# Cross-attention written over from split bfloat16 operands in full-height products to float32 operands in 32-row tiles

## The chip, the cores and the metric

The kernel runs on one core of a Trainium2 chip, as one launch. The metric is the device time of one execution in microseconds. TensorE (PE) multiplies, with a queue of its own for weight loads (PEld); VectorE (DVE) and ScalarE (ACT) read the products out of PSUM; GpSimd (POOL) works on SBUF alone and issues the indirect DMAs; SyncE (SP) issues the other DMAs. PSUM has eight banks of 512 float32 columns.

## The reference

One block of a gated cross-attention transformer, over 4 batches of 256 positions with 256 features. All inputs and the output are float32.

```
x = x + tanh(g_xattn) * xattn(layernorm(x), ctx, pos)      # 32 heads of 8 features
    q = rope(xn @ Wq, pos);  k, v = split(ctx @ Wkv);  k = rope(k, pos)
    w = softmax(q k^T / sqrt(8));  out = (w v) @ Wout + bout
x = x + tanh(g_ffn) * ffn(layernorm(x))                    # 64 experts, the best 8 of each token
    logits = y @ router_weight^T; each token's row goes to 8 experts (128 slots each)
    h = silu(g) * u of gate_up_proj;  h @ down_proj;  weighted sum of the 8
```

## The kernel before, in words

Every engine has its own instruction list, written by hand, and waits on semaphores. The program has three stages: a start that makes tables and the first batch's q and k, the attention with the routing of the tokens beside it, and the experts.

The attention is a pipeline over 32 items: 4 batches of 8 groups, each group g with 4 heads of all 256 queries. A step of the loop (`step`) issues work for several items at once: the logits of item n, the shifted logits of item n-2, and the product with v of item n-3 (`LAG` = 3).

- q and k are held in bfloat16 parts. Each head has 64 columns (`PARTS`) in `qsp` and `ksp`: six groups of 8 that hold the high, middle and low parts (`PROD` = 48), and two columns for the row maximum. Thus two heads fill the 128 rows of one product. `split_q` on DVE (L925 to 943) and `copy_k` on ACT with `rest_of_k` on POOL make the parts once per batch.
- `t1` (L530) turns four heads of q and k with eight bfloat16 transposes into `psT1`; ACT copies them to `qT` and, block by block, to `kT` (`evac_qk`, L743).
- `logits` (L544) gives q k^T of two heads for 128 queries, one 512-column product at a time into one of two banks `psS`; `row_max` on DVE (L945) takes the maxima of 512 columns, and two small instructions (`store_max`, L953) write the maximum in two parts into `qsp`. `t2` (L551) turns q again, now with its maxima, and `qm` takes the copy.
- `shifted` (L561) gives the transposed logits less the maximum, 256 columns at a time, in two banks `psST`; ACT takes the exponent of 512 columns (`expo`, L751) into `probs`.
- `pv` (L573) multiplies by v: eight products of 256 float32 columns, each into 32 rows of `psO`, so that four heads lie side by side in the array's columns. A constant column of v gives the sum of the weights. `evac_ot`, `ot` and `norm` turn and scale the result.

The projections (`ctxT`, `xnT`, `q`, `kv0`, `kv1` of the next batch; `attnT`, `wout`, `ynT`, `logit`, `rank` of the batch before) share one bank, `psX`, and stand in the steps where the table `SLOT` (L300) puts them. DVE's side work stands in `BESIDE` (L1093). POOL turns q and k by the rope tables (`turn`, L353), and sends each batch's rows to their expert slots with 16 indirect DMAs (`scatter`, L1324). The last batch's routing stands behind the last item, as does its scatter; `root(B)` is put ahead of the last three scatters of the batch before (L1346).

The experts begin once all scatters have landed (SP waits at L436). Per expert PE transposes 128 slots, multiplies, transposes, multiplies; the terms are scattered to HBM and summed at the end.

## Time and profile before

| | |
|---|---|
| median of 3 runs | 404.86 us (403.02 to 404.94) |
| the profiled execution, its own time | 404.36 us |
| its span, first to last instruction | 402.5 us |
| mean granted clock of TensorE | 0.885 of 2.4 GHz |
| busy in the span: PE, DVE, ACT, POOL | 282.1, 248.9, 220.9, 194.6 us |
| the first logits start, the last logits start | 29.6 us, 217.2 us |
| the last item is scaled | 228.7 us |
| the experts start, their terms have landed | 274.1 us, 373.7 us |

A row of a busy engine gives its busy time, its number of instructions, the mean of one in ns, and the idle time just before it with what ended that. A float32 product is two MATMUL instructions, each with a weight load; the ends of matmuls are modelled, and some of their records can be missing. A product's duration holds its passage through the array as well, so the rate of a row of products is read from start to start.

### The profile page before, as it was taken

How to read it: one execution, taken by the hardware profiler on the slowest of the kernel's cores; microseconds unless marked ns; L12 is line 12 of the kernel's file. 1: busy time of each engine (PE TensorE's matmuls, PEld its weight loads, DVE VectorE, ACT ScalarE, POOL GpSimd, SP SyncE). 2: the span in 40 equal slices, each digit the busy share in tenths (PEclk: the TensorE clock that was granted, in tenths of full speed). 3: DMA queues.
4: the chain of work that ended last, by engine and by line, in shares of the span. 5: the costliest groups of instructions: out<-in, count | busy, mean ns of one | idle time of the engine just before them, and what ended most of it. 6: DMA issues, size and time to landing. Idle time of an engine off the chain costs nothing. (4 is left out here: it accounts for less than half of the span.)

```text
span 402.5 us, 7907 instructions
## 1 busy us (share of the span) xinstructions
PE 282.1 (70%) x2088; PEld 196.4 (49%) x2110; DVE 248.9 (62%) x680; ACT 220.9 (55%) x485; POOL 194.6 (48%) x218
## 2 busy tenths in 40 slices
PE   4629788997889958889988712007999999996000
PEld 1315344654446534445654312006999999994000
DVE  5559967679887649688679124003666666663397
ACT  2547859887898855789888502001555555553000
POOL 6683721046125795127701773760666666667000
PEclk9999969999999997899999965556999999999555
DMA  7999999800007998304400327848999877733796
GB/s 205 373 401 381 281 214 220 219 2 1 2 2 235 343 343 257 125 0 150 150 16 2 130 107 226 283 171 286 312 360 387 276 236 229 228 129 107 311 424 216
DMA packets 54156, 83.95 MB, mean 209 GB/s; under 512 B 5730, under 2 KB 48075, under 8 KB 53104
## 3 DMA queue, kind: packets, MB, share of 16 engines
q1 hardware_dynamic: 46960, 64.44, 50.4%
q0 software_dynamic: 7168, 19.17, 12.9%
q8 instruction: 13, 0.21, 0.2%
q14 instruction: 15, 0.12, 0.1%
HBM read 42.41 MB, written 42.99 MB: 212 GB/s over the span
## 5 line engine op out<-in xcount | busy, mean ns | idle before, releaser
L950 DVE TENSOR_REDUCE nmax<-psS 128x2 f32<-128x512 f32 x128 | 83.7, 683 | 20.5 <-PE psS L548 12.5
L1384 POOL DMA_INDIRECT terms<-ye,xe x64 | 62.2, 972 | 40.0 <-issue 37.3
L756 ACT ACTIVATE probs<-psST 128x512 f32<-128x512 f32 x128 | 70.7, 599 | 11.6 <-PE psST L568 10.7
L1348 POOL DMA_INDIRECT slots<-rows,idx x48 | 47.3, 986 | 20.6 <-issue 16.1
L677 PE MATMUL psST<-wgu,xeT 128*128 (+1 forms) x256 | 53.9, 334 | 0.1
L568 PE MATMUL psST<-qm,kT 128*128 128x256 bf16 x256 | 46.2, 283 | 7.4 <-DVE nmax L950 4.9
L860 ACT ACTIVATE sg<-psST 128x96 f32<-128x96 f32 x64 | 16.1, 251 | 53.8 <-PE psST L677 53.8
L670 PE MATMUL psS<-identf,xe 128*128 128x128 f32 x128 | 25.7, 284 | 28.2 <-DMA xe<-slots 28.2
L548 PE MATMUL psS<-kT,qT 128*128 128x512 bf16 x106 | 38.4, 396 | 9.9 <-DVE nmax L950 9.1
L1187 DVE COPY xeT<-psS 128x256 f32<-128x256 f32 x64 | 27.2, 424 | 28.6 <-PE psS L670 26.2
L866 ACT ACTIVATE ye<-psT,xe 128x256 f32<-128x256 f32 x64 | 30.4, 475 | 22.0 <-PE psT L689 21.9
L677 PEld LDWEIGHTS psST<-wgu,xeT 128*128 128x128 f32 x256 | 41.6, 196 | 0.6 <-DVE xeT L1187 0.5
L670 PEld LDWEIGHTS psS<-identf,xe 128*128 128x128 f32 x128 | 24.8, 196 | 31.6 <-issue 28.4
L689 PE MATMUL psT<-wd,hT 96*128 (+1 forms) x128 | 38.2, 381 | 0.0
L1192 DVE TENSOR_TENSOR hsb<-psST,sg 128x96 f32<-128x96 f32 x64 | 16.5, 258 | 34.6 <-ACT sg L860 34.6
L747 ACT COPY kT<-psT 64x512 bf16<-64x512 bf16 x64 | 37.2, 581 | 0.4
L581 PE MATMUL psO<-probs,vaug 128*32 128x256 f32 x512 | 36.0, 401 | 0.7 <-ACT probs L756 0.7
L568 PEld LDWEIGHTS psST<-qm,kT 128*128 128x128 bf16 x256 | 22.4, 100 | 25.4 <-ACT probs L756 12.7
L1225 DVE TENSOR_TENSOR fin<-fin 128x1024 f32<-128x1024 f32 (+2 forms) x24 | 18.1, 778 | 11.6 <-DMA fin<-terms 10.7
L548 PEld LDWEIGHTS psS<-kT,qT 128*128 128x128 bf16 x128 | 11.4, 98 | 26.6 <-DVE nmax L950 25.7
L745 ACT COPY qT<-psT 128x512 bf16<-128x512 bf16 x32 | 18.9, 592 | 8.1 <-PE psT L540 7.9
L540 PE MATMUL psT<-identb,qsp 128*128 128x128 bf16 x128 | 14.5, 229 | 10.2 <-DVE qsp L943 7.6
(165 smaller groups left out, 497.4 us busy)
## 6 DMA issues: line engine op xcount, KB each, us to landing
slots<-zrow SPq DMA_DIRECT2D x1, 12288.0 KB, 37.3
xe<-slots SPq DMA_DIRECT2D x64, 192.0 KB, 3.8
wgu<-in_L_ffn_gate_up_proj SPq DMA_DIRECT2D x24, 384.0 KB, 6.0
terms<-zrow SPq DMA_DIRECT2D x8, 1024.0 KB
fin<-terms SPq DMA_DIRECT2D x8, 1024.0 KB, 11.9
wd<-in_L_ffn_down_proj SPq DMA_DIRECT2D x4, 1536.0 KB, 24.3
wgu<-in_L_ffn_gate_up_proj SPq DMA_DIRECT2D x2, 1536.0 KB, 13.6
terms<-ye,xe POOLq DMA_INDIRECT x64, 3.3
```

Source lines behind the costliest of these rows:

```text
L548: pe.matmul(psS[t][:], qT[:, g % 4, ct * N + t * P:ct * N + (t + 1) * P], kT[:, g % 4, ct, :], start=True, stop=True).then_inc(s_full, 1)
L568: last = pe.matmul(psST[h][:, kc * N:(kc + 1) * N], kT[:, g % 4, ct, h * N + kc * P:h * N + (kc + 1) * P], qm[:, g % 2, ct * N:(ct + 1) * ...
L581: last = pe.matmul(psO[32 * j:32 * j + 32, 0:N], vaug[:, kc, (4 * g + j) * VCOLS:(4 * g + j + 1) * VCOLS], probs[:, g % 2, (2 * j + kc) * ...
L670: last = pe.transpose(bank_xT[par][:, c * C:(c + 1) * C], xe[:, r, c:D:DC], identf[:])
L677: last = pe.matmul(bank_gu[par][:, 0:I2], xeT[:, par, c * C:(c + 1) * C], wgu[:, e, c * I2:(c + 1) * I2], start=(c == 0), stop=(c == DC - 1))
L689: pe.matmul(bank_y[par][:, 0:D], hT[0:I, par, :], wd[0:I, e, :], start=True, stop=True).then_inc(y_full, 1)
L747: last = act.copy(kT[64 * h:64 * h + 64, slot, :, h * N:(h + 1) * N], psT1[64 * h:64 * h + 64, 2 * N:4 * N].rearrange("p (c n) -> p c n", ...
L756: act.activation(probs[:, g % 2, j * 2 * N:(j + 1) * 2 * N], psST[j % 2][:], ACT.Exp, scale=SCALE).then_inc(exp_done, 1)
L866: act.activation(ye[:, r % YES, :], bank_y[r % 2][:, 0:D], ACT.Copy, scale=xe[:, r, bass.ds(D + e, 1)]).then_inc(ye_ready, 1)
L950: dve.tensor_reduce(nmax[:, g % 2, t, 2 * ct:2 * ct + 2], psS[t][:].rearrange("p (h k) -> p h k", h=2), AX.X, ALU.max, negate=True).then_i ...
L1348: pool.indirect_dma_start(out=slots, out_offset=bass.IndirectOffsetOnAxis(ap=idx[:, t, k:k + 1], axis=0), in_=there[:, t, :], in_offset=No ...
L1384: pool.indirect_dma_start(out=terms, out_offset=bass.IndirectOffsetOnAxis(ap=xe[:, e % RING, ID + e:ID + e + 1].bitcast(U32), axis=0), in_ ...
```

## The change

The attention's operands are float32 now, and the bfloat16 parts are gone.

- A head has 16 columns (`HROWS`) in `qp` and `kp`: 8 features, one for the maximum (in `kp` a 1), and zeros. Two heads fill 32 rows, and eight heads (an octet, two items) fill 128 after a transpose. `kbd` holds k twice, each copy with one head of every pair set to zero by `parity`, so that one 32-row product serves two heads without mixing them.
- `logits` are 32-row products of 512 columns. The two of a call (`PAIR`) lie in neighbouring row groups and write two banks; an even item uses rows 0 to 63 of the array, an odd one rows 64 to 127 (`quad_rows`). `shifted` is likewise in 32-row products, of 256 columns, for the item three steps back (`AHEAD_ST`), which lies in the other half of the rows; `pv` is for the item four steps back.
- `row_max` takes 1024 columns at a time (four heads), and writes the negative maxima straight into `qp`; `expo` takes 1024 columns. Each of `psS[0]`, `psS[1]` and `psST` is one tile of two banks.
- `t1`, `t2`, `psT1`, `psT2`, `qT`, `kT`, `qm`, `split_q`, `copy_k`, `rest_of_k` and `store_max` are gone. In their place stand jobs on `psX`: `TT` (every second item: the maxima's q of one octet and the plain q of the octet two on), and `KK` (every fourth item: k of two octets, followed by four copies on ACT).
- The loops over batches are written out, `rows`, `idx`, `attn` and `vaug` have two buffers, a batch's routing comes one batch later in the pipeline, and POOL clears the maxima (`clear_maxima`). `root` of the last batch stands after nine of the 16 scatters of the batch before it.
- The experts' code is as it was; its banks have other names.

```diff
-PARTS = 64
-PROD = 48
-MAXROWS = 50
+HROWS = 16
 VCOLS = 32
-LAG = 3
+PAIR = 2
+AHEAD_ST = 3
+AHEAD_PV = 4
...
-        qsp = sb("qsp", [P, 2 * TB * H * PARTS], BF16)
-        ksp = sb("ksp", [P, 2 * TB * H * PARTS], BF16)
+        qp = sb("qp", [P, 2, TB, H * HROWS], F32)
+        kp = sb("kp", [P, 2, TB, H * HROWS], F32)
         probs = sb("probs", [P, 2, 4 * 2 * N], F32)
-        vaug = sb("vaug", [P, TB, H * VCOLS], F32)
-
-
-        qT = sb("qT", [P, 4, 2 * N], BF16)
-        kT = sb("kT", [P, 4, 2, 2 * N], BF16)
-        qm = sb("qm", [P, 2, 2 * N], BF16)
+        vaug = sb("vaug", [P, 2, TB, H * VCOLS], F32)
+
+
+        qq = sb("qq", [P, 2, 2 * N], F32)
+        kbd = sb("kbd", [P, 4, 2, N], F32)
         ksb = sb("ksb", [P, TB * D], F32)
+        ctxall = sb("ctxall", [P, NT, CD], F32)
         assert top[0] <= end_of_weights, (top[0], end_of_weights)
         top[0] = end_of_weights
...
-        psT1 = psum("psT1", [P, 4 * N], BF16)
-        psT2 = psum("psT2", [P, 4 * N], BF16)
-        psS = [psum(f"psS{i}", [P, 2 * N], F32) for i in range(2)]
-        psST = [psum(f"psST{i}", [P, 2 * N], F32) for i in range(2)]
+        psS = [psum(f"psS{i}", [P, 4 * N], F32) for i in range(TB)]
+        psST = psum("psST", [P, 4 * N], F32)
         psO = psum("psO", [P, 2 * N], F32)
         psX = psum("psX", [P, 2 * N], F32)
         ps_ot = psO[:, N:2 * N]
-        bank_xT = [psS[0], psS[1]]
-        bank_gu = [psST[0], psST[1]]
+        bank_xT = [psS[0][:, 0:2 * N], psS[0][:, 2 * N:4 * N]]
...
+        STEPS = ITEMS + AHEAD_PV
...
+        def quad_rows(n, i):
+
+            r = PAIR * (n % OCT) + i
+            return slice(32 * r, 32 * r + 32)
...
+                elif name == "TT":
+                    pe.wait_ge(max_done, 4 * (b + 1))
+                    first, then = divmod(b, 4), divmod(b + 2, 4)
+                    for t in range(TB):
+                        last = pe.transpose(psX[:, t * P:(t + 1) * P],
+                                            qp[:, first[0] % 2, t, first[1] * P:(first[1] + 1) * P], identf[:])
+                    if then[0] < B:
+                        pe.wait_ge(q_rot, then[0] + 1)
+                        for t in range(TB):
+                            last = pe.transpose(psX[:, N + t * P:N + (t + 1) * P],
...
+            def logits(n, t):
+
+                o = n // OCT
+                if n % OCT == 0 and t == 0:
+                    pe.wait_ge(psx_free, use[("TT", o - 2) if o > 1 else ("QQ", 0)] + 1)
+                    pe.wait_ge(psx_free, use["KK", o // 2] + 1)
+                need(pe, max_done, 2 * n + t - 1)
+                for i in range(PAIR):
+                    mine = quad_rows(n, i)
+                    pe.matmul(psS[t][:, i * 2 * N:(i + 1) * 2 * N], qq[mine, o % 2, N + t * P:N + (t + 1) * P],
+                              kbd[mine, o % 4, :, :].rearrange("p h k -> p (h k)"), start=True, stop=True).then_inc(s_full, 1)
+
+            def shifted(n, h):
+
+                o = n // OCT
+                if n % OCT == 0 and h == 0:
+                    pe.wait_ge(psx_free, use["TT", o] + 1)
+                need(pe, exp_done, 2 * n + h)
+                for kc in range(TB):
+                    for i in range(PAIR):
+                        mine = quad_rows(n, i)
+                        here = i * 2 * N + kc * N
+                        ins = pe.matmul(psST[:, here:here + N], kbd[mine, o % 4, h, kc * P:(kc + 1) * P],
+                                        qq[mine, o % 2, 0:N], start=True, stop=True)
+                        if kc == TB - 1:
+                            ins.then_inc(st_full, 1)
+
...
+            def step(n):
+                new, mid, old = item(n, 0), item(n, AHEAD_ST), item(n, AHEAD_PV)
+                if new is not None:
+                    logits(new, 0)
+                if mid is not None:
+                    shifted(mid, 0)
+                if old is not None:
+                    pv(old)
+                for job in first_jobs(n):
+                    do(*job)
+                if new is not None:
+                    logits(new, 1)
+                if mid is not None:
+                    shifted(mid, 1)
+                if old is not None:
+                    ot(old)
+                for job in second_jobs(n):
+                    do(*job)
...
+                elif name == "KK":
+                    act.wait_ge(parity_ready, 1)
+                    for o in range(2):
+                        for h in range(2):
+                            last = act.activation(kbd[:, 2 * (b % 2) + o, h, :], psX[:, o * N:(o + 1) * N], ACT.Copy,
+                                                  scale=parity[:, h:h + 1])
+                    last.then_inc(psx_free, 1)
...
+            def expo(n, h):
+                act.wait_ge(st_full, 2 * (2 * n + h + 1))
+                if h == 0:
+
+                    need(act, pv_done, n - 1)
+                act.activation(probs[:, n % 2, h * 4 * N:(h + 1) * 4 * N], psST[:], ACT.Exp, scale=SCALE).then_inc(exp_done, 1)
...
-            def split_q(b, part):
-
-                to, v, left = parts_of(qsp, b), by_head(qsb), by_head(rest)
-                if part == 0:
-                    dve.wait_ge(q_rot, b + 1)
...
+            def row_max(n, t):
+
+                b, g = divmod(n, G)
+                dve.wait_ge(s_full, 2 * (2 * n + t + 1))
+                dve.tensor_reduce(qp[:, b % 2, t, :].rearrange("p (h r) -> p h r", r=HROWS)[:, 4 * g:4 * g + 4, HD],
+                                  psS[t][:].rearrange("p (h k) -> p h k", h=4), AX.X, ALU.max,
                                   negate=True).then_inc(max_done, 1)
...
-            def store_max(b, g, part):
...
+            def clear_maxima(b):
+
+                hold(pool, psx_full, use["TT", 4 * b - 5] + 1)
+                pool.memset(padded(qp, b)[:, :, HD:HD + 1], 0.0).then_inc(q_cleared, 1)
...
+            for b in range(B):
+                if b + 1 < B:
+                    if b >= 1:
+                        clear_maxima(b + 1)
+                    rotate(b + 1, "q")
+                if b == 2:
+                    pool.wait_ge(slots_filled, 16)
+                if b >= 2:
...
```

PE's list, in the first batch, from one `ot` to the next, before. L540 is `t1`, L548 `logits`, L557 `t2`, L568 `shifted`, L581 `pv`, L591 `ot`; "x2" counts instructions in a row.

```order
-L591 MATMUL psO<-identf,otsb 128x128 x2
-L540 MATMUL psT<-identb,qsp 128x128 x4
-L540 MATMUL psT<-identb,ksp 128x128 x4
-L548 MATMUL psS<-kT,qT 128x512 x2
-L557 MATMUL psT<-identb,qsp 128x128 x4
-L548 MATMUL psS<-kT,qT 128x512
-L568 MATMUL psST<-qm,kT 128x256 x2
-L548 MATMUL psS<-kT,qT 128x512
-L568 MATMUL psST<-qm,kT 128x256 x2
-L581 MATMUL psO<-probs,vaug 32x256 x8
-L568 MATMUL psST<-qm,kT 128x256 x4
```

The same engine in two steps after the change. L537 is `logits`, L550 `shifted`, L565 `pv`, L495 `KK`, L574 `ot`, L472 `kv`, L483 and L488 `TT`.

```order
+L537 MATMUL psS<-kbd,qq 128x512 x2
+L550 MATMUL psST<-qq,kbd 128x256 x4
+L565 MATMUL psO<-probs,vaug 32x256 x8
+L495 MATMUL psX<-identf,kp 128x128 x4
+L537 MATMUL psS<-kbd,qq 128x512 x2
+L550 MATMUL psST<-qq,kbd 128x256 x4
+L574 MATMUL psO<-identf,otsb 128x128 x2
+L472 MATMUL psX<-wkv,ctxT 128x512
+L537 MATMUL psS<-kbd,qq 128x512 x2
+L550 MATMUL psST<-qq,kbd 128x256 x4
+L565 MATMUL psO<-probs,vaug 32x256 x8
+L483 MATMUL psX<-identf,qp 128x128 x2
```

The twelve bfloat16 transposes of a step are gone. The products of `logits` are as many columns in all as before, four of 512, and so are those of `shifted`, eight of 256; each is float32 now, and a call of `logits` stands directly ahead of a call of `shifted`, twice in a step.

DVE's list around the split of q in the first batch, before. L950 is `row_max`, L978 the copy to `qm`, L960 and L963 `store_max`, L931 to L941 `split_q`, L970 and L972 `norm`.

```order
-L978 COPY qm<-psT 128x512
-L950 TENSOR_REDUCE nmax<-psS 128x2 x2
-L960 CAST qsp<-nmax 128x2x4
-L931 COPY qsp<-zeros 128x64x2
-L932 CAST qsp<-qsb 128x64x24
-L963 TENSOR_TENSOR qsp<-nmax,qsp 128x2x4
-L970 RECIPROCAL rden<-psO 128x8
-L972 TENSOR_TENSOR attn<-psO,rden 128x2x32
-L939 TENSOR_TENSOR rest<-qsb,qsp 128x512
```

And steps of DVE after the change, with a part of the routing (L872, L877: the residual and its statistics).

```order
+L848 TENSOR_REDUCE qp<-psS 128x4 x2
+L857 RECIPROCAL rden<-psO 128x8
+L859 TENSOR_TENSOR attn<-psO,rden 128x2x32
+L872 SCALAR_TENSOR_TENSOR xall<-psX,gates,xall 128x512
+L848 TENSOR_REDUCE qp<-psS 128x4
+L877 BN_STATS stat_71<-xall 128x6 x2
+L848 TENSOR_REDUCE qp<-psS 128x4
+L857 RECIPROCAL rden<-psO 128x8
```

DVE has two maxima and the two instructions of `norm` in a step, and nothing in its list in the attention waits for POOL's turned q any more.

## Rows read from the trace of the kernel before

**Rows 1.** Busy time by engine in two stretches; PEclk, DMA share, GB/s.

```profile
29.60:217.20 187.60, 160.24 (x1352) 93.38 (x1372) 144.49 (x365) 150.96 (x310) 77.47 (x78) 0.95 0.54 159
274.10:373.70 99.60, 94.35 (x576) 87.33 (x576) 55.70 (x192) 46.48 (x128) 62.22 (x64) 0.96 0.76 255
```

**Rows 2.** A timeline between 131 and 133 us: start, duration.

```profile
131.24 1.07 PE L581 MATMUL psO<-probs,vaug 128*32 128x256 f32 x16
```

**Rows 3.** The lines of `q`, `kv` and `pv`: min/median/max in ns.

```profile
L493 PEld LDWEIGHTS psX<-wq,xT x32: 186/190/337, 14.0 to 133.5; 128*128 128x128 f32 x32
L493 PE MATMUL psX<-wq,xT x32: 379/379/767, 14.0 to 133.7; 128*128 128x256 f32 x32
...
L497 PE MATMUL psX<-wkv,ctxT x16: 592/595/1222, 5.9 to 141.0; 128*128 128x512 f32 x16
...
L581 PEld LDWEIGHTS psO<-probs,vaug x512: 106/110/178, 44.3 to 226.7; 128*32 128x32 f32 x171
```

**Rows 4.** The timeline, four transposes and four instructions of `q`.

```profile
127.23 0.66 PE L485 MATMUL psX<-identf,xn 128*128 128x128 f32 x4
...
133.08 1.03 PE L493 MATMUL psX<-wq,xT 128*128 128x256 f32 x4
```

**Rows 5.** The costliest groups by line and form, DVE and ACT.

```profile
L950 DVE TENSOR_REDUCE nmax<-psS 128x2 f32<-128x512 f32 x128 | 83.7, 683 | 20.5 <-PE psS L548 12.5 <-remote 7.8
L756 ACT ACTIVATE probs<-psST 128x512 f32<-128x512 f32 x128 | 70.7, 599 | 11.6 <-PE psST L568 10.7
L866 ACT ACTIVATE ye<-psT,xe 128x256 f32<-128x256 f32 x64 | 30.4, 475 | 22.0 <-PE psT L689 21.9
L1225 DVE TENSOR_TENSOR fin<-fin 128x1024 f32<-128x1024 f32 x8 | 9.8, 1221 | 10.7 <-DMA fin<-terms 10.7
L779 ACT CAST ksp<-rt 128x1024 bf16<-128x1024 f32 (+1 forms) x4 | 4.2, 1056 | 1.9 <-POOL rt L1274 1.9
```

**Rows 6.** The timeline: hand-overs between ACT and PE.

```profile
119.62 1.07 PE L581 MATMUL psO<-probs,vaug 128*32 128x256 f32 x16
119.86 0.60 ACT L756 ACTIVATE probs<-psST 128x512 f32<-128x512 f32 x1
...
120.62 0.61 PE L568 MATMUL psST<-qm,kT 128*128 128x256 bf16 x4
...
120.76 0.37 ACT L765 COPY otsb<-psO 128x256 f32<-128x256 f32 x1 [0.30 <-PE psO L581]
```

**Rows 7.** The timeline around the split of q, third batch.

```profile
144.33 1.29 POOL L360 TENSOR_TENSOR rt<-qsb,cosT 128x512 f32<-128x512 f32 x1
...
148.83 0.23 DVE L931 COPY qsp<-zeros 128x128 bf16 x1 [5.39 <-POOL qsb L366]
...
151.81 0.59 PE L557 MATMUL psT<-identb,qsp 128*128 128x128 bf16 x4 [4.88 <-issue]
```

**Rows 8.** The timeline of the start.

```profile
19.94 0.69 DVE L366 TENSOR_TENSOR qsb<-rest,probs 128x512 f32<-128x512 f32 x1
...
29.63 1.06 PE L548 MATMUL psS<-kT,qT 128*128 128x512 bf16 x2
```

**Rows 9.** The timeline behind the last logits.

```profile
220.50 0.17 DVE L1083 TENSOR_SCALAR idx<-best 128x16 uint32<-128x16 f32 x1
...
221.62 1.06 POOL L1348 DMA_INDIRECT slots<-rows,idx  x1 [2.10 <-DVE idx L1083]
...
228.51 0.23 DVE L972 TENSOR_TENSOR attn<-psO,rden 128x64 f32<-128x64 f32 x1
...
234.37 0.17 DVE L1004 TENSOR_SCALAR mv<-mv 128x2 f32<-128x2 f32 x1
...
238.03 0.74 POOL L1320 TENSOR_TENSOR rstd<-mv,half_neg 128x2 f32<-128x2 f32 x1
...
249.77 1.01 POOL L1348 DMA_INDIRECT slots<-rows_last,idx  x1 [2.25 <-DVE idx L1083]
...
268.97 0.97 POOL L1348 DMA_INDIRECT slots<-rows_last,idx  x1 [0.31 <-issue]
```

More of the change, by code:

```diff
@@ L95, in flamingo @@
     ITEMS = B * G
+    OCT = 2
     SCALE = float(HD) ** -0.5
@@ L324, in jobs_at @@
-        def jobs_at(region, g):
-            has = {"first": prep, "middle": prep + epi, "last": epi, "tail": []}[region]
-            return [n if n and n.removesuffix("_a") in has else None for n in SLOT.get(g, (None,) * 3)]
-        def item(region, b, g, back):
-            if region == "tail" and g >= back:
-                return None
-            if g >= back:
-                return b, g - back
-            return None if region == "first" else (b - 1, g - back + G)
-        def regions(eng, body):
-            body("first", 0)
-            with eng.Fori(1, B - 1) as b:
-                body("middle", b)
-            body("last", B - 1)
@@ new lines, in flamingo, with item @@
+        START = [("ctxT", 0), ("kv0", 0), ("kv1", 0), ("xnT", 0), ("q", 0), ("QQ", 0), ("KK", 0)]
+        END = [(name, B - 1) for name in EPI]
+        USES = START + [job for n in range(STEPS) for job in first_jobs(n) + second_jobs(n)] + END
+        use = {job: i for i, job in enumerate(USES)}
+        assert len(use) == len(USES)
+        def item(n, back):
+            return n - back if 0 <= n - back < ITEMS else None
+        def quad_rows(n, i):
+            r = PAIR * (n % OCT) + i
+            return slice(32 * r, 32 * r + 32)
@@ L561, in shifted @@
-            def shifted(b, g, j):
-                h, ct = j % 2, j // 2
-                if j == 0:
-                    pe.wait_ge(qm_ready, b * G + g + 1)
-                need(pe, exp_done, b * H + 4 * g + j - 1)
-                for kc in range(TB):
-                    last = pe.matmul(psST[h][:, kc * N:(kc + 1) * N],
-                                     kT[:, g % 4, ct, h * N + kc * P:h * N + (kc + 1) * P],
-                                     qm[:, g % 2, ct * N:(ct + 1) * N], start=True, stop=True)
-                last.then_inc(st_full, 1)
@@ L717, in _, with do @@
         def _(act):
-            def take_ctx(b):
-                act.copy(ctxc[:], ctxall[:, bass.ds(b * TB, TB), :]).then_inc(ctxc_ready, 1)
-            def do(region, b, name):
-                if name in (None, "q_a", "wout_a", "wout", "logit", "rank"):
-                    return
-                act.wait_ge(psx_full, use(region, b, name) + 1)
+            def do(name, b):
+                act.wait_ge(psx_full, use[name, b] + 1)
                 if name in ("xnT", "ynT"):
@@ L791, in weights_of, with evac_ot @@
+            def evac_ot(n):
+                act.wait_ge(pv_done, n + 1)
+                act.copy(otsb[:, n % 2, :], psO[:, 0:N]).then_inc(ot_ready, 1)
+            def weights_of(e):
+                act.wait_ge(nbest_ready, e + 1)
+                need(act, weighed, e)
                 for t in range(TB):
@@ L1121, in step @@
[L1121 to L1147 removed]
+                    need(dve, scattered[e % 2], 16 * NSC * (e // 2))
@@ L1149, in _, with step @@
+            def step(n):
+                new, old = item(n, 0), item(n, AHEAD_PV)
+                if new is not None:
+                    row_max(new, 0)
+                beside(n, 0)
+                if new is not None:
+                    row_max(new, 1)
+                if old is not None:
+                    norm(old)
+                beside(n, 1)
             dve.wait_ge(rstd1_ready, 1)
```

742 lines of the change are left out of this document (269 added, 473 removed).

## The prediction

> **What bounds the kernel now.** I read the busy times by stretch first. In [rows 1] the attention runs from 29.6 to 217.2 us: 187.6 us for 32 items, 5.86 us an item, in which PE is busy 160, ACT 151 and DVE 144. No engine is far ahead; the stretch ends with PE, which is busy 85% of it, and a change that takes work from one engine alone would move little. The experts, 99.6 us with PE busy 94, are not changed, and neither is the sum of the terms behind them. So everything is decided by the price of a step, and by what stands between the last item and the experts.
>
> Two places besides the plain step. Once a batch DVE comes to the split of q and waits for POOL's turned q: 5.4 us in [rows 7], and PE stands 4.9 us behind it, since the maxima queue behind the waiting split. And behind the last item the rows of two batches go out on POOL one after another: in [rows 9] the first 13 of 16 scatters stand ahead of `root`, which waits for POOL until 238.03 although its input was written at 234.5; the last batch's scatters run from 249.77 to 269.94, 16 at 1.28 us each.
>
> **The step after the change, PE.** A float32 product is two instructions. A 256-column one lasts 379 ns and the next starts 0.22 us later ([rows 4]: four in 1.03 us, less 0.38, over three); one of 512 columns lasts 216 ns longer, so it holds its rows for 0.43. Hence a product of 512 columns is 0.86 us and one of 256 is 0.43. Transposes go at 0.13 us ((0.66 less 0.27) over three, [rows 4]).
> `logits` has four products of 512 and `shifted` eight of 256 in a step, 3.44 us each if every product had the array to itself. But a call of `logits` and the call of `shifted` behind it use four different row groups: each group has 0.86 us of work. If all four stream at once, a half step costs 0.86 and both halves 1.72. No row of before has products in 32 rows. The nearest is `pv`, whose float32 products lie in four column groups, four deep: 16 instructions in 1.07 us [rows 2], which is four rounds of 0.22 and the passage of the last. They stand in the list with the two instructions of one product next to each other, so the overlap does not need them interleaved. That is the price I take; the bounds are 1.72 and 6.9.
> The rest of a step: `pv` 0.86 as before; transposes, per batch 16 for `ot`, 24 for `TT` and `KK`, 14 others, 54 at 0.13, a step's share 0.88; `q` and `wout` (3.46), `kv` (1.72), `logit` and `rank` (some 1.1, small products) by eight, 0.79. The sum is 4.25 us, against 5.86 now.
>
> **The step, by the buffer.** `psST` is one tile now: `shifted` of the next half waits until ACT has read the whole of this one. One round is 0.86 of streaming, 0.17 until the last result is there, the exponent of 1024 columns, and two hand-overs. The exponent: 599 ns for 512 columns [rows 5], 512 more at the pace of ACT's copies and casts, 1.03 us (1.06 for a cast of 1024 columns, which I take as the upper end; twice 0.60 would be the worst). Hand-overs: 0.16 from the end of an exponent to the product behind it, 0.07 from a product to the copy, [rows 6]. Together 2.29 us, twice a step: 4.6. This is more than PE's 4.25, so the buffer sets a bare step. Where `q` or `wout` (1.73) stands between two rounds, PE needs 0.86 + 0.26 + 1.73 = 2.85 and the step is 0.56 longer, twice a batch; where `KK`'s four copies of 0.475 (a copy with a scale column, [rows 5]) stand between two exponents, ACT is some 1 us late, twice a batch. (1.1 + 2) over 8 is 0.4: **5.0 us a step**.
>
> **The others in the step.** DVE: 1024 columns at 1.22 us ([rows 5], an addition of that width; 0.68 and 1.37 are the ends), twice, `norm` 0.43, a share of the routing 0.8: 3.7. ACT: two exponents 2.06, `otsb` 0.37, `TT`'s copy every other step 0.3, `KK` 0.475, the jobs 0.7: 3.9. POOL per batch: 16 scatters 20.5, two turns of 4.3 ([rows 7], from 144.33 to the end of the wait), bias, `root` and weights 4: 33 of 40 us, close, but its k is wanted at group 7 and is there near group 6. None of them leads. The transposes and parts that are removed cost ACT most (three copies of 0.6 an item become one every other item); they are inside these sums. The waits of [rows 7] have no counterpart: PE, not DVE, now waits for the turned q, and by the budget of POOL above it is there some two steps before it is wanted.
>
> **Start.** The turned q is there at 20.63 [rows 8]. Then four transposes, a copy of 512 columns, four transposes for k, four copies: 0.66 + 0.6 + 0.66 + 1.6 + hand-overs 0.3 gives the first logits at 24.4 instead of 29.6. The three steps without `shifted` are set by DVE's maxima (2.44 a step) and by `q` of the next batch: 10 us.
>
> **The sum.** 24.4 + 10 + 29 steps of 5.0 (145) + three steps that only drain, at the buffer's 4.6 (13.8; shorter before, some 3) + 2.5 for the last `pv`, its copy, transpose and `norm` = 195.7 us for the last item scaled, against 228.7 [rows 9]. The routing of batch 2 now ends in the second drained step: index at 189.6, first scatter 1.1 later as in [rows 9], nine scatters of 1.28, so POOL reaches `root` at 202.2. Its input is there 5.8 us after the last item ([rows 9], 228.73 to 234.54), 201.5. From `root` to the end of the last scatter it was 31.9 us (238.03 to 269.94); POOL has the other seven scatters out by then. So 234.1 instead of 269.94, 35.8 us earlier. The experts follow unchanged: 404.4 less 35.8 is 368.6, **369 us**. (The profiled execution had 404.36, its span 402.5; the median of the runs shown is 404.86, within 0.2%.)
>
> **Rivals.**
> *The groups overlap only two by two* (the pair of a call, but not `logits` with `shifted`). Each half costs 0.86 more: 4.25 + 1.72 and some 0.2 of waits, 6.2 a step, 29 x 1.2 = +35: **404 us**, no change. For it: such a mix of calls is shown nowhere. Against: nothing in four column groups of [rows 2] holds back.
> *Row groups start in program order* (the other side). If an instruction may not start before the one ahead of it in the list has started, the two instructions of a product, on the same rows, hold back everything behind them. `logits` then starts at 0, 0.43, 0.43, 0.86, and the eight of `shifted` at 0.86, 1.07, 1.07, 1.29 and so on to 1.72, ending at 1.94 instead of 0.86. With 2.15 more the step is 6.6 to 6.7, +49: **418 us**. It decides from a half of about 1.7 us. The same place has a second form: the weight loads. They are 128 columns wide, 0.19 us [rows 3], where `pv`'s are 32 wide and 0.11; twelve of them in a half, one after another, are 2.3 us, and the time some 430; quite without overlap it would be near 500. Against both is the one row we have, 16 instructions in 1.07 us, where starts in order would have needed nine rounds, 2.1 us.
> The Trainium skill (TensorE: Matmul & The Clock Gate, The mechanism) states of packed tiles that matmuls start and end strictly in program order, with no reordering. By that rule the half would cost 1.94 and the kernel about 418 us; for column groups this trace disagrees, 1.07 us against 2.1, and so I give the rule little for row groups.
> *Four groups overlap, but the step is longer*: hand-overs at each wait that before hid under other buffers, or the granted clock, which fell for part of the attention now (0.95 in [rows 1]). At 5.6 a step, +17: **387 us**.
>
> **How the numbers follow.** Four groups at 4.7 to 5.3 a step: 0.60 (356 to 380 us); longer steps 0.12 (380 to 395); two by two 0.12 (395 to 412, of either sign); order, loads or no overlap 0.16 (above 412). The range from 355 to 406 takes in the first two and most of the third, 0.8; the likeliest case's own is 356 to 380. A measurement of this kernel can tell 0.5%, 2 us, from no change. Faster 0.6 + 0.12 + 0.05 = 0.77, same 0.03, slower 0.20.
>
> **What would show it.** Products in `psS` and `psST` with starts a few ns apart over four row groups, a half of each 0.86 us; `max` 1.22 and the exponent 1.03 us; PE's waits on the exponent between the halves, and none of DVE on POOL; first logits at 24.4; the last item at 196; 32 to 36 us less up to the last scatter, and the experts at 99.6 us again. The prediction is wrong if `shifted` starts only when `logits` has ended, if starts in a row group wait for one another, or if the clock is granted at 1.2 GHz over much of the attention.

## The result and the profile after

| | median (range) | runs |
|---|---|---|
| before | 404.78 us (403.02 to 404.94) | 4 |
| changed | 390.98 us (388.92 to 394.14) | 4 |
| ratio | 0.9675, 95% interval 0.9604 to 0.9746 | |

The change gives 3.25%, 13.8 us, where 36 us were forecast (369 us). The sign is as forecast, and so is the overlap of four row groups; the gain is 38% of what was forecast. Everything below is read from the changed kernel's profiled execution (388.92 us, span 387.1, the fastest of its four) unless another is named.

The first view is the busy time in the fill (the steps from the first `logits` to the first `shifted`), the rest of the attention and the experts; the columns are those of [rows 1].

```profile
25.60:41.20 15.60, 15.54 (x44) 6.88 (x46) 6.77 (x7) 2.13 (x4) 4.11 (x6) 0.59 1.05 386
41.20:209.50 168.30, 163.21 (x1531) 96.98 (x1529) 104.29 (x215) 107.62 (x181) 66.37 (x76) 1.00 0.52 150
257.80:357.90 100.10, 94.90 (x576) 87.61 (x576) 55.73 (x192) 46.47 (x128) 62.24 (x64) 0.96 0.77 254
```

PE is now busy 163.2 of 168.3 us, 97%, where it was 85% in [rows 1], and DVE and ACT have fallen to 104 and 108. The experts are as long as before (100.1 for 99.6). The granted clock of the fill is 0.59.

The groups by line: busy time, mean ns, idle time before.

```profile
L848 DVE TENSOR_REDUCE qp<-psS 128x4 f32<-128x1024 f32 x64 | 78.3, 1224 | 64.2 <-PE psS L537 64.0
L717 ACT ACTIVATE probs<-psST 128x1024 f32<-128x1024 f32 x64 | 65.7, 1026 | 51.1 <-PE psST L550 51.1
```

The maxima (1224 ns) and the exponent (1026 ns) have the durations forecast, and both engines wait for PE. So the forecast's miss is not there. The next view is PE in a half step in which `logits` (L537) and `shifted` (L550) start together, and what follows (L574 is `ot`).

```profile
129.20 0.70 PE L537 MATMUL psS<-kbd,qq 32*128 32x512 f32 x2
129.21 0.70 PE L550 MATMUL psST<-qq,kbd 32*128 32x256 f32 x4
129.73 0.59 PE L537 MATMUL psS<-kbd,qq 32*128 32x512 f32 x2
129.75 0.60 PE L550 MATMUL psST<-qq,kbd 32*128 32x256 f32 x4
130.28 0.44 PE L574 MATMUL psO<-identf,otsb 128*128 128x128 f32 x2
```

All four row groups stream at once: 12 instructions, 3.44 us of streaming in all, are through in 1.08 us (129.20 to 130.28). Four instructions of `shifted` start before the second ones of `logits`, which stand ahead of them in the list. But it is 1.08, and the forecast had 0.86. And in other half steps `shifted` comes late:

```profile
145.71 0.70 PE L537 MATMUL psS<-kbd,qq 32*128 32x512 f32 x2
145.73 0.70 PE L550 MATMUL psST<-qq,kbd 32*128 32x256 f32 x4
...
146.79 0.44 PE L574 MATMUL psO<-identf,otsb 128*128 128x128 f32 x2
147.03 1.02 ACT L717 ACTIVATE probs<-psST 128x1024 f32<-128x1024 f32 x1 [0.63 <-PE psST L550]
147.16 1.13 PE L537 MATMUL psS<-kbd,qq 32*128 32x512 f32 x4
148.20 1.13 PE L550 MATMUL psST<-qq,kbd 32*128 32x256 f32 x8
149.26 1.07 PE L565 MATMUL psO<-probs,vaug 128*32 128x256 f32 x16
```

Here PE has only `ot` between two halves and comes to the next `shifted` before the exponent has read `psST`; `logits` runs alone, and `shifted` behind it, 0.15 us after the exponent's end. PE is busy all the time and yet waits for ACT: a busy share of 97% hides it.

To see what sets the pace I took the 63 gaps from one `shifted` to the next (its first start; 164.5 us in all from 41.27 us on), sorted by what PE does between them:

| between two `shifted` | count | median gap | mean gap |
|---|---|---|---|
| `pv` and a short job | 26 | 2.67 | 2.70 |
| `pv` alone | 5 | 2.25 | 2.26 |
| `ot` and nothing or a short job | 20 | 2.47 | 2.46 |
| `ot` and `kv`, `q` or `wout` | 10 | 2.98 | 2.89 |

(The first two have neither, since the first `pv` comes one step later.) `pv` with four transposes is PE's own work: 1.08 + 1.00 + 0.59 = 2.67. The bare gaps are the round of `psST`: from one `shifted` over the exponent to the next. One gap is set by neither; it is the longest, 3.68 us, and in it `pv` waits for DVE, which reads the `ot` before it out of `psO` late, behind a piece of the routing:

```profile
127.61 1.07 PE L565 MATMUL psO<-probs,vaug 128*32 128x256 f32 x16 [0.95 <-DVE attn L859]
```

The fill:

```profile
25.66 3.78 PE L537 MATMUL psS<-kbd,qq 32*128 32x512 f32 x8 [1.75 <-ACT kbd L704]
...
33.06 2.08 PE L537 MATMUL psS<-kbd,qq 32*128 32x512 f32 x4
35.07 3.67 PE L468 MATMUL psX<-wq,xT 128*128 128x256 f32 x8
38.67 1.13 PE L537 MATMUL psS<-kbd,qq 32*128 32x512 f32 x4
```

Until 38 us everything takes twice its time: a `logits` call 2.08 and then 1.13, `q` 3.67. The granted clock is 0.50 there, the lower level, 1.2 GHz. It answers to [rows 8], and to the longest durations in [rows 3]. The tail, to [rows 9]:

```profile
190.34 0.72 POOL L1148 TENSOR_TENSOR rstd<-mv,half_neg 128x2 f32<-128x2 f32 x1 [10.73 <-DVE mv L886]
...
210.31 0.23 DVE L859 TENSOR_TENSOR attn<-psO,rden 128x64 f32<-128x64 f32 x1
...
217.51 0.17 DVE L886 TENSOR_SCALAR mv<-mv 128x2 f32<-128x2 f32 x1
...
219.93 0.74 POOL L1148 TENSOR_TENSOR rstd<-mv,half_neg 128x2 f32<-128x2 f32 x1
...
251.34 0.97 POOL L1174 DMA_INDIRECT slots<-rows,idx  x1 [0.30 <-issue]
...
257.81 1.10 PE L629 MATMUL psS<-identf,xe 128*128 128x128 f32 x4 [29.94 <-DMA xe<-slots]
```

Where the 20.4 us between the forecast's span (402.5 less 35.8, 366.7) and the span of 387.1 came in:

| point | forecast | measured | late in all |
|---|---|---|---|
| first `logits` | 24.4 | 25.7 | 1.3 |
| first `shifted` | 34.4 | 41.3 | 6.9 |
| last item scaled | 195.7 | 210.5 | 14.8 |
| last scatter ends | 234.1 | 252.3 | 18.2 |
| end of the span | 366.7 | 387.1 | 20.4 |

So three parts are open: the fill (5.6 us, and 1.3 ahead of it), the steps with the drain (7.9; the drain is the last steps, which have no new item), the tail (3.4, and 2.2 behind it). The experiments go at them. Each is measured as a ratio to the kernel before on the same chip; the changed kernel's ratio is 0.9675.

### The profile page after: what moved, and what is told of

Same layout as the page of the kernel before. It is cut to its first block and busy times, and to the rows that moved or that the text cites. A ratio compares the mean times of both kernels' runs of the same rounds, so it can differ in the third digit from the quotient of the medians.

```text
span 387.1 us, 7113 instructions
## 1 busy us (share of the span) xinstructions
PE 293.7 (76%) x2206; PEld 203.3 (53%) x2206; DVE 205.4 (53%) x513; ACT 169.4 (44%) x342; POOL 182.9 (47%) x214
## 5 line engine op out<-in xcount | busy, mean ns | idle before, releaser
L848 DVE TENSOR_REDUCE qp<-psS 128x4 f32<-128x1024 f32 x64 | 78.3, 1224 | 64.2 <-PE psS L537 64.0
L717 ACT ACTIVATE probs<-psST 128x1024 f32<-128x1024 f32 x64 | 65.7, 1026 | 51.1 <-PE psST L550 51.1
L1223 POOL DMA_INDIRECT terms<-ye,xe x64 | 62.2, 973 | 41.8 <-issue 39.2
L537 PE MATMUL psS<-kbd,qq 32*128 32x512 f32 x256 | 75.3, 669 | 2.3 <-ACT kbd L704 2.3
L550 PE MATMUL psST<-qq,kbd 32*128 32x256 f32 x512 | 72.4, 399 | 1.2 <-ACT probs L717 0.9
L636 PE MATMUL psS<-wgu,xeT 128*128 (+1 forms) x256 | 54.3, 336 | 0.1
L550 PEld LDWEIGHTS psST<-qq,kbd 32*128 32x128 f32 x512 | 44.8, 184 | 13.5 <-issue 5.9
L636 PEld LDWEIGHTS psS<-wgu,xeT 128*128 128x128 f32 x256 | 42.0, 198 | 0.5 <-DVE xeT L1029 0.5
L782 ACT ACTIVATE ye<-psST,xe 128x256 f32<-128x256 f32 x64 | 30.4, 475 | 22.0 <-PE psST L648 21.4
L648 PE MATMUL psST<-wd,hT 96*128 (+1 forms) x128 | 38.2, 381 | 0.0
L565 PE MATMUL psO<-probs,vaug 128*32 128x256 f32 x512 | 34.3, 385 | 1.7 <-DVE attn L859 0.9
L537 PEld LDWEIGHTS psS<-kbd,qq 32*128 32x128 f32 x256 | 20.3, 191 | 19.5 <-issue 15.5
L565 PEld LDWEIGHTS psO<-probs,vaug 128*32 128x32 f32 x512 | 13.4, 109 | 17.7 <-issue 11.3
## 6 DMA issues: line engine op xcount, KB each, us to landing
terms<-zrow SPq DMA_DIRECT2D x8, 1024.0 KB, 10.7
wgu<-in_L_ffn_gate_up_proj SPq DMA_DIRECT2D x2, 1536.0 KB, 13.8
```

Of the source, the lines that this page charges most:

```text
L537: pe.matmul(psS[t][:, i * 2 * N:(i + 1) * 2 * N], qq[mine, o % 2, N + t * P:N + (t + 1) * P], kbd[mine, o % 4, :, :].rearrange("p h k -> p ...
L550: ins = pe.matmul(psST[:, here:here + N], kbd[mine, o % 4, h, kc * P:(kc + 1) * P], qq[mine, o % 2, 0:N], start=True, stop=True)
L565: last = pe.matmul(psO[32 * j:32 * j + 32, 0:N], vaug[:, b % 2, kc, (4 * g + j) * VCOLS:(4 * g + j + 1) * VCOLS], probs[:, n % 2, here:her ...
L636: last = pe.matmul(bank_gu[par][:, 0:I2], xeT[:, par, c * C:(c + 1) * C], wgu[:, e, c * I2:(c + 1) * I2], start=(c == 0), stop=(c == DC - 1))
L648: pe.matmul(bank_y[par][:, 0:D], hT[0:I, par, :], wd[0:I, e, :], start=True, stop=True).then_inc(y_full, 1)
L717: act.activation(probs[:, n % 2, h * 4 * N:(h + 1) * 4 * N], psST[:], ACT.Exp, scale=SCALE).then_inc(exp_done, 1)
```

## The experiments

### The steps: is the overlap the gain, and what is the worth of it?

A product of 16 columns on the whole array is put ahead of each `shifted` (`e3_fence`):

```diff
                 need(pe, exp_done, 2 * n + h)
+                pe.matmul(psST[:, 0:16], identf[:], identf[:, 0:16], start=True, stop=True)
                 for kc in range(TB):
```

> A product of 16 columns that uses the whole array is put ahead of every `shifted`, so that its row groups cannot run beside those of `logits`; nothing else changes, and its result is overwritten. It measures what the overlap of four row groups is worth. Theory (the overlap is the gain, PE's work sets most halves): a half in which both now run together costs 0.87 + 0.15 + 1.07 = 2.1 instead of 1.08 us; some 43 of 56 such halves are on PE's path, so about +45 us, 436. Rival (the round of `psST` is the real limit and would hide it): at most +15 us, below 406.

Measured: 473.94 us, the median of 472.15, 472.38, 475.50 and 494.07; the ratio, 1.1714 (1.1655 to 1.1773), is that of the first three. PE around a half:

```profile
152.99 1.13 PE L537 MATMUL psS<-kbd,qq 32*128 32x512 f32 x4
154.04 0.40 PE L546 MATMUL psST<-identf 128*128 128x16 f32 x2
154.37 1.13 PE L551 MATMUL psST<-qq,kbd 32*128 32x256 f32 x8
155.43 1.07 PE L566 MATMUL psO<-probs,vaug 128*32 128x256 f32 x16
```

`logits` 1.06, the product 0.33 (I had put 0.15), `shifted` 1.06: 2.45 a half for 1.08. Apart, the two calls cost 2.12; together 1.08. The overlap of `logits` with `shifted` is complete, and without it this design loses by 17%, part of that by the fence's own 0.33. The time is 38 us above the 436 that I gave, and one more part of it is the clock, which was granted at its lower level in two stretches of the attention, although PE was busy all through them:

```profile
192.00:211.00 19.00, 19.00 (x90) 9.51 (x88) 4.77 (x7) 6.55 (x11) 12.39 (x13) 0.55 0.34 126
257.00:288.00 31.00, 30.74 (x161) 18.52 (x163) 8.64 (x32) 10.23 (x18) 13.99 (x17) 0.51 0.21 77
```

The gaps there are up to 6.86 us where the same work takes 4.03 elsewhere; compared kind by kind, they are an estimated 16 of the 82 us by which the sum of the gaps grew (164.5 to 246.3). The rest, some 66, is far above the 15 of the rival: the theory stands, its price does not.

### Why 1.08 and not 0.86?

Each pair of calls is issued twice (`e7_double`):

```diff
...
-                if new is not None:
-                    logits(new, 0)
-                if mid is not None:
-                    shifted(mid, 0)
+                for last in (False, True):
+                    if new is not None:
+                        logits(new, 0, last)
+                    if mid is not None:
+                        shifted(mid, 0, last)
...
```

> In every half step the calls of `logits` and of `shifted` are issued twice, one pair behind the other, to the same places (the second writes what the first wrote). It tells apart why a half takes 1.07 us and not 0.86. Theory (a fixed cost of 0.21 us for a change of shape: the first load of weights, 0.1, and the start of the next product on the whole array, 0.1): a doubled half takes 1.07 + 0.86 = 1.93 us, and since PE's work then sets all halves, the whole is about 390 + 56 x 0.86 less the waits that vanish (13 x 1.0 of late `shifted`): some 425 to 435. Rival (four row groups stream more slowly than one, 1.07 for 0.86): a doubled half takes 2.14 and the whole is 12 us above that, 437 to 447.

Measured: 447.27 us (444.82 to 448.75), ratio 1.1042 (1.1005 to 1.1078).

```profile
122.35 0.70 PE L537 MATMUL psS<-kbd,qq 32*128 32x512 f32 x2
122.37 0.70 PE L552 MATMUL psST<-qq,kbd 32*128 32x256 f32 x4
...
123.75 0.59 PE L537 MATMUL psS<-kbd,qq 32*128 32x512 f32 x2
123.77 0.60 PE L552 MATMUL psST<-qq,kbd 32*128 32x256 f32 x4
124.29 0.44 PE L576 MATMUL psO<-identf,otsb 128*128 128x128 f32 x2
```

A doubled half that runs through is 1.94 us (30 of the 57 with both calls in their place), 0.86 more than the single one. Four groups stream at the full rate; the 0.21 is paid once, however long the half is. In the single half it stands at both ends: the first instructions of a group hold it 0.53 us (129.20 to 129.73) where the next ones need 0.43, and the whole-array product starts 0.54 behind the last pair, again 0.11 more. The total is above the 425 to 435 that I gave and at the upper end of the rival's: the 48 us for the streaming stand in it, but the fill at half speed doubled too (first `shifted` at 50.8, 9.5 later), and the late `shifted` did not go away: the other 27 halves took 2.0 to 3.0. The length of the half decides here, not the total.

### Does PE or the buffer's round set a gap?

Three kernels. In `e2_banks` the exponent of a half is two, one a bank, with a wait for each:

```diff
-                need(pe, exp_done, 2 * n + h)
                 for kc in range(TB):
                     for i in range(PAIR):
+                        if kc == 0:
+                            need(pe, exp_done, 2 * (2 * n + h) - 1 + i)
...
+                for i in range(PAIR):
+                    act.wait_ge(st_full, 2 * (2 * n + h) + i + 1)
+                    here = (2 * h + i) * 2 * N
+                    act.activation(probs[:, n % 2, here:here + 2 * N], psST[:, i * 2 * N:(i + 1) * 2 * N], ACT.Exp,
+                                   scale=SCALE).then_inc(exp_done, 1)
```

> The exponent of a half is taken in two of 512 columns, one for each bank of `psST`, and `shifted` waits for each bank by itself. Theory (the buffer's round sets the gaps behind `ot`, 2.25 to 2.47 us, where PE has only 1.35 us of work and some products): a round falls to about 1.9 us, `shifted` no longer starts 0.8 to 1.0 us behind its `logits` (13 times now), a step falls from 5.2 to some 4.8 us, PE's own work, and the whole by about 10 us, to 381. Rival (PE's work alone sets the step, and the late `shifted` is only a symptom): ACT pays 64 x 0.17 us more and the step stays at 5.2, 390 to 393.

Measured: 389.64 us (387.99 to 392.26), ratio 0.9652 (0.9611 to 0.9694): no difference from the changed kernel, and not the 381 of the theory. Yet the rival is not right either, since the gaps did move (table below). PE shows where the gain went:

```profile
60.53 0.70 PE L537 MATMUL psS<-kbd,qq 32*128 32x512 f32 x2
60.89 0.45 PE L551 MATMUL psST<-qq,kbd 32*128 32x256 f32 x1
61.07 0.59 PE L537 MATMUL psS<-kbd,qq 32*128 32x512 f32 x2
61.18 1.23 PE L551 MATMUL psST<-qq,kbd 32*128 32x256 f32 x7
62.34 1.07 PE L566 MATMUL psO<-probs,vaug 128*32 128x256 f32 x16
```

The first product of `shifted` starts at 60.89, 0.15 us behind the exponent of its bank. The second, on other rows and into the other bank, starts 0.40 us behind it (61.29, among the seven of the fourth line), and `pv` 1.06 us behind that, as in the half at 148.20. So the call lasts 1.45 us instead of 1.06, and what the gap behind `ot` won, the gap with `pv` lost.

In `e5_pv_half` `pv` leaves out the second half of the keys (`for kc in range(1)`), 0.43 us less for PE in each step:

> `pv` multiplies only the first 256... of its two halves of the keys (8 instructions instead of 16), so the second half of the keys is left out of the weighted sums. PE has 0.43 us less to do in each step, all of it between the first and the second `shifted` of a step. Theory (each half of a step lasts as long as the longer of PE's own work and the round of `psST`, 2.25 to 2.47 us): the 24 gaps with `pv` and a job fall from 2.67 to about 2.4, the others stay, and the whole falls by 7 to 9 us, to 382 to 384. Rival one (PE's work alone): 32 x 0.43 = 13.8 us less, 377. Rival two (the round alone, as the prediction had it for a bare step): no change, 390 to 392.

Measured: 378.84 us (378.12 to 379.79), ratio 0.9376 (0.9354 to 0.9399), 12.1 us less. In `e6_exp_half` ACT takes only half of the exponents, and `pv` reads that half for all heads:

```diff
-                        here = (2 * (j % 2) + j // 2) * 2 * N + kc * N
+                        here = 2 * (j % 2) * 2 * N + kc * N
...
-                act.activation(probs[:, n % 2, h * 4 * N:(h + 1) * 4 * N], psST[:], ACT.Exp, scale=SCALE).then_inc(exp_done, 1)
+                act.activation(probs[:, n % 2, h * 4 * N:h * 4 * N + 2 * N], psST[:, 0:2 * N], ACT.Exp, scale=SCALE).then_inc(exp_done, 1)
```

> The exponent is taken of the first 512 of the 1024 columns of a half, and `pv` reads those for all four heads, so half of the exponents are left out; PE's work is unchanged. A round of `psST` is 0.43 us shorter, without the waits for two banks of the run before. Theory (the longer of the two, half by half): the gaps behind `ot` that have no job or a short one fall from 2.47 to 2.05, the gaps with `pv` and a job stay at 2.67; some 13 gaps of 0.4 and half a dozen bare ones of 0.2 at the end: 6 to 7 us less, 384. Rival one (PE's work alone): no change, 390 to 392. Rival two (the round alone): 56 x 0.43 = 24 us less, 367.

Measured: 384.03 us (382.91 to 385.10), ratio 0.9489 (0.9465 to 0.9512), 7 us less. The median gaps of the three, in us:

| | changed | two banks | `pv` halved | exponents halved |
|---|---|---|---|---|
| `pv` and a short job (26) | 2.67 | 2.94 | 2.32 | 2.67 |
| `pv` alone (5) | 2.25 | 2.19 | 2.25 | 2.08 |
| `ot` and nothing or a short job (20) | 2.47 | 2.00 | 2.40 | 2.05 |
| `ot` and a long job (10) | 2.98 | 2.98 | 2.98 | 2.97 |
| sum of all 63 | 164.5 | 163.0 | 154.8 | 156.0 |

Less work for PE shortens the gaps with `pv` and a job, down to the round, and leaves the bare ones at 2.25. A shorter exponent shortens those behind `ot`, and those with `pv` alone down to PE's own 1.08 + 1.00 = 2.08, and leaves the ones with a job. Each gap but the one of 3.68 us is the longer of the two, the round being longer (2.63 us) where ACT's four copies for `KK` stand in it. With `pv` halved the sum fell by 9.7 us; the median time fell by 12.1, more than the 7 to 9 that I gave and nearer to the 13.8 of PE alone, so it is the gaps by kind that speak against PE alone, and not the total. With the exponents halved the sum fell by 8.5 and the median time by 7, and neither rival's 0 or 24 came. The second and third runs settle what the first could not.

### The fill: half speed, or a wait?

Transposes of the identity into `psST`, not yet in use, fill PE's waits: 16 ahead of the turned q, 4 ahead of the first k, 10 ahead of the first `logits` (`e1_warm`), and 6 more in each of the first two steps (`e9_fill`):

```diff
+            def keep_busy(times):
+                for i in range(times):
+                    pe.transpose(psST[:, (i % 4) * P:(i % 4 + 1) * P], identf[:], identf[:])
+
+            keep_busy(16)
             do("QQ", 0)
+            keep_busy(4)
             do("KK", 0)
             pe.wait_ge(wrT_ready, 1)
             pe.wait_ge(wout_in, 16)
+            keep_busy(10)
```

> Thirty transposes of the identity are added where PE waits ahead of the first item (16 before the turned q, 4 before the first k, 10 before the first `logits`), into `psST`, which nothing uses yet. Theory (cold fill): in the changed kernel the clock is granted at 0.5 from about 22 to 39 us, `logits` takes 2.0 us a call instead of 1.1 and the second batch's `q` 3.7 instead of 1.8, so that the first `shifted` starts at 41.3 instead of the predicted 34.4. With PE kept busy the clock stays at 1.0, the first `shifted` starts at 35 to 36 and the whole is 5 to 6 us faster, about 385. Rival (the fill waits for something else: maxima, the turned q of POOL, or the clock falls all the same or falls later): the first `shifted` stays at 40 or later and the time at 389 to 393.

Measured: 386.12 us (383.85 to 388.17), ratio 0.9525 (0.9476 to 0.9574). The median is near the theory's 385, but in the profiled execution, with 388.17 the slowest of the four, the full speed did not last:

```profile
25.23 1.99 PE L537 MATMUL psS<-kbd,qq 32*128 32x512 f32 x8 [0.66 <-ACT kbd L712]
...
29.89 0.72 PE L460 MATMUL psX<-identf,xn 128*128 128x128 f32 x4 [1.00 <-DVE xn L849]
30.53 1.77 PE L537 MATMUL psS<-kbd,qq 32*128 32x512 f32 x4
32.23 3.78 PE L468 MATMUL psX<-wq,xT 128*128 128x256 f32 x8
```

Two calls in 1.99 us instead of 3.78; then PE stands for 1.00 us, and just behind that the durations double again. The first `shifted` came at 40.87. So the next kernel fills these steps too, with the changed kernel in the same series (`c0_changed`):

> Only PE's waits in the fill are filled with transposes of the identity: 30 ahead of the first item and 6 in each of the first two steps. Theory (the fill was priced at the durations of full speed, and ran at half): with products of 0.69 instead of 1.19 us from the first `logits` on, the first `shifted` starts at 36.4 instead of 41.3 in every run and all that follows is 4 to 5 us earlier: 386 us, 4.5 below the changed kernel of this call. Rival (the time lost in the fill is made up later by waits for POOL's rows or the experts' weights): less than 2 us below it.

> The changed kernel itself, on the same chip as the next two, so that a difference of a per cent can be told. Nothing is changed. Expected: 388 to 393 us, median 390.5, ratio to before 0.966 to 0.969.

Measured: `c0_changed` 389.63 us (388.73 to 391.72), ratio 0.9650 (0.9622 to 0.9677); `e9_fill` 384.40 us (383.12 to 386.16), ratio 0.9522 (0.9495 to 0.9550), 5.2 us less.

```profile
25.62 1.13 PE L537 MATMUL psS<-kbd,qq 32*128 32x512 f32 x4 [0.66 <-ACT kbd L714]
...
32.31 1.99 PE L468 MATMUL psX<-wq,xT 128*128 128x256 f32 x8
34.23 1.13 PE L537 MATMUL psS<-kbd,qq 32*128 32x512 f32 x4
...
36.84 0.60 PE L550 MATMUL psST<-qq,kbd 32*128 32x256 f32 x4
```

From the first `logits` on every product has its duration of full speed, and the first `shifted` starts at 36.8 instead of 41.3: the theory is shown. The fill is then 11.2 us; 10 were forecast.

### The tail: POOL's backlog

POOL stands 10.7 us ahead of batch 2's `root` at 190.34, with twelve scatters behind it, and works without a break from there to the last scatter. Eight of them are put ahead (`e4_tail`):

```diff
+                mid = NSC - EARLY if b == B - 1 else EARLY
+                if b >= 2:
+                    scatter(b - 2, range(EARLY, mid))
                 if b >= 1:
                     root(b - 1)
                 if b >= 2:
-                    scatter(b - 2, range(EARLY, NSC))
+                    scatter(b - 2, range(mid, NSC))
```

> In the last batch's round of POOL eight of the twelve scatters of batch 1 are put ahead of `root` of batch 2, where POOL stands idle for 10.7 us (179.6 to 190.3), instead of behind it. Theory (POOL is behind in the tail: it is busy without a break from 190.3 to the last scatter and reaches `root` of the last batch at 219.9 where its input is there at 217.7): the scatters of batch 2 start when the index is there (206.5 instead of 208.7), `root` starts at 217.8, and the last scatter ends 2.2 us earlier: 388.8. Rival (what follows the last item on PE, DVE and ACT sets it, or the experts start when their weights are in): no change, 391.

Measured: 390.04 us (389.12 to 392.24), ratio 0.9656 (0.9614 to 0.9698), not to be told from the changed kernel. In the profile the way from the last item scaled to the last scatter's end is 40.6 instead of 41.8 us. With the fill (`e10_fill_pool`):

> The filling of the run before, and eight scatters of batch 1 ahead of `root` of batch 2 on POOL. Theory (POOL's backlog and the chain behind the last `root` stand side by side in the tail, some 1 us apart): 1 us below the run before, 385. Rival (no effect of the order on POOL): the same as the run before. A loss of more than 1 us would say that the earlier scatters hold back the last batch's `root` or the transfers of weights.

Measured: 383.92 us (382.06 to 385.83), ratio 0.9518 (0.9494 to 0.9542), the same as `e9_fill`. In the medians the order on POOL gives 0.5 and 0.9 us, and the measurement cannot tell either from nothing. With seven scatters instead of nine ahead of the last `root`, and transposes ahead of the experts (`e8_warm_tail`):

> Two repairs together: transposes of the identity fill PE's waits ahead of the first item (30), in the first two steps (6 each) and ahead of the experts (120), and on POOL eight scatters of batch 1 go ahead of `root` of batch 2, and seven instead of nine scatters of batch 2 ahead of the last `root`. Theory (cold clock in the fill, and POOL a little late in the tail): first `shifted` at 35 to 37 us, the last item scaled at 205, the last scatter at 246 instead of 252.3, the first products of the experts at 0.65 instead of 1.65 us for four: 380 us. Rival (the clock falls all the same, since other idle time stays, and the tail's chain is DVE's and PE's): 386, as with the first filling alone.

Measured: 387.19 us (384.38 to 388.31), ratio 0.9585 (0.9566 to 0.9605), not the 380 of the theory. The 120 transposes ended 16 us ahead of the first expert and its products were at half speed as before; the whole was 0.7% slower than `e10_fill_pool`, which I cannot explain from the one profiled execution (384.38, its fastest). The first `shifted` came at 36.4 as expected. The last `root` came at 212.8, 7.1 us earlier than in the changed kernel, but the last scatter ended at 247.6, only 4.7 earlier: what POOL puts off ahead of `root` it has to do behind it, and nothing is won.

The fastest kernels are thus `e9_fill` and `e10_fill_pool`, 5% faster than before and 1.3% faster than the changed one.

## Why the prediction missed

The direction and the overlap of the likeliest case came, and the time lies in the range from 355 to 406, but not in the likeliest case's own: 36 us were promised and 13.8 came.

- **The price of a half step, 0.86 us: this is the step that failed most.** It was the streaming alone. Every half also pays 0.21 us that does not grow with its length: it is 1.08. `pv` is 1.00 and was put at 0.86, though [rows 6] has the next call 1.00 us behind its start (119.62 to 120.62). PE's sum is then 4.25 + 0.21 x 2 + 0.14 = 4.8 us a step, above the 4.6 of the buffer.
- **The buffer's round, 2.29 us:** measured 2.25, and 2.47 where both calls had started together: the exponent then starts 0.24 us after the call behind `shifted` (146.79 to 147.03) where it is 0.12 otherwise (149.26 to 149.38), and the next `shifted` comes 0.15 instead of 0.05 behind its end. So the size was right in part by luck: the forecast's 0.16 for that hand-over was read from [rows 6], where `shifted` starts 1.00 us behind `pv`, as it does in 27 of the 32 items there; so the row tells PE's own work, and no wait for ACT. The structure, the longer of PE and buffer half by half, was right and is shown by `e5_pv_half` and `e6_exp_half`. But with 0.21 more a half, 26 of 63 gaps are PE's, at 2.70, where the forecast took them as the buffer's. The mean step is 5.2 instead of 5.0, and steps and drain cost 7.9 us more than forecast.
- **The fill, 10 us:** measured 15.6. It was summed from full-speed durations, with 1.22 us a maximum in the lead. The lower level costs 4.4 us of it (36.84 for 41.27); 1.2 stay open. The rows to see it were there: in [rows 3] `q` takes up to 767 ns and `kv` up to 1222 where their medians are 379 and 595, and the longest are those of the start; [rows 8] has two instructions of the first `logits` in 1.06 us. The forecast named the lower clock as a danger for "much of the attention" and not for the fill. The first logits were 1.3 late: the turned q was there at 21.07 instead of 20.63, and the two times four transposes took 0.90 and 1.12 instead of 0.66 each, again at the lower level.
- **The tail, from the last item to the last scatter, 38.4 us:** measured 41.8, before 41.2. POOL came to `root` 9.4 us behind the last item and not 6.5, and `root`'s input was there after 7.1 and not 5.8. Its 33 of 40 us a batch hold as a sum of their parts; that its wait at 190.3 stands ahead of twelve scatters was missed. Moving them won 1.2 us of this way in the profile and nothing that the times can tell, so this step was too hopeful rather than a lever.
- **What held:** the maximum 1.22, exponent 1.03, no wait of DVE for POOL's q, experts 100.1 for 99.6, all four row groups within 20 ns of each other.
- **The rivals:** two by two (404) did not come: apart is 2.12 us, together 1.08. Starts in program order (418) did not come either: in the half at 129.20 the second instructions of `logits` start at 129.73, those of `shifted` behind them in the list at 129.53. The Trainium skill (TensorE: Matmul & The Clock Gate, The mechanism) states that packed matmuls start and end in program order. By that rule the half would be 1.94, by this trace it is 1.08. "Four groups overlap, but the step is longer", 387 us, had a chance of 0.12 and was the one that came, by a longer step, though 5.2 and not 5.6, and a cold fill.

What stays open: why the exponent starts later when both calls start in the same instant, the 2.2 us between the last scatter and the end (the experts start 5.5 instead of 4.2 us behind it, and take 0.9 longer with the sum of the terms), why the 0.21 us of a half is paid, and the spread of 5 us between executions. In the profiled one of `c0_changed` the clock was granted at 0.63 from 127.5 to 132 us, just behind a wait of PE of 0.95 us, and at 0.64 from 202 to 216 us; the last item came 4.0 us later than here (scaled at 214.6), but the span is only 1.3 us longer. So these are places of it, not all.

## What to carry to other kernels

Price a packed call by the start of the call behind it, not by its streaming: here it paid 0.14 us (`pv`) to 0.21 us (a half) beside the streaming, and with three in a step that was enough to hand the lead from the buffer to PE in 26 of 63 gaps. Price the start of a kernel from rows of its own start, minimum and maximum, never from the median of a line. And where two resources alternate, write down each gap with its own longer side; an average of each, or a busy share of 97%, shows neither.

## What the runs showed of the hardware

- Four row groups of float32 products of two calls stream at once at the full rate: 1.08 us for what costs 2.12 apart.
- A product of 16 columns on the whole array between them cost 0.33 us.
- A doubled half costs 1.94 us and a single one 1.08: 0.86 for the streaming, and 0.21 that is paid once.
- The clock was granted at its lower level while PE was busy without a break (`e3_fence`, 0.55 from 192 to 211 us, `pv` 1.94 us for 1.07).
- The granted clock in a trace can be wrong. In the kernel before it stands at 1.00 from 29.6 to 33.0 us, where the first instructions of `logits` last 634 ns and later ones 379. In `e6_exp_half` it stands at 1.00 over the fill while its products have the durations of 0.50:

```profile
25.60:38.00 12.40, 12.36 (x29) 5.71 (x30) 5.54 (x6) 0.96 (x2) 2.21 (x4) 1.00 1.06 401
...
29.98 2.08 PE L537 MATMUL psS<-kbd,qq 32*128 32x512 f32 x4
31.99 1.13 PE L460 MATMUL psX<-identf,xn 128*128 128x128 f32 x4
```

The Trainium skill (TensorE: Matmul & The Clock Gate, Seeing it yourself) warns that clock events in such traces have been observed to be unreliable; this trace agrees, and a product's duration, 2.08 against 1.13 us, is the surer sign.
